# Expert tiles of a fused transformer block taken in three phases, and work reordered on every engine

## What was changed

- The table of tiles is made in three steps: 9 tiles from batches 0 and 1 (`FIRST_TILES`), 8 more from batch 2, 22 from batch 3. The first 9 are loaded, and the first two turned, within batch 3 (step 12). The first tile's products stand ahead of the last values product and the output product of batch 3.
- The second norm, the choice and the ranks of batch 3 stand one or two tiles later (`LAST_...`).
- GpSimd's stores of rows are cut into pieces of one to eight and spread; its other work is reordered around them.
- VectorE's size and sign of the gates (`mod_gates`) for the first half stand within batch 1's q/k/v preparation; weight splits stand elsewhere.
- The reciprocal root of the norms of q and k takes 7 operations behind the first guess where it took 9, with other constants.
- At the start: batch 0's norm stands ahead of what needs beta and the gate columns, three modulation products come first where there were four, `wv` is loaded behind gamma and beta, the bias moves to VectorE, and the first scores wait for the first 128 keys alone.

```diff
...
-    HEAT_START = (4, 16, 8, 4)
+    HEAT_START = (2, 4, 14, 4, 4)
...
-    HEAT_STEPS = ((8, 9, 12, 13, 15), (6, 8, 12, 13), (6, 8, 12, 14), (2, 3, 6, 8, 10, 11, 12, 13, 14, 15))
-    LAST_CENTER, LAST_NORM, LAST_TURN, LAST_LOGIT, LAST_RANK = 0, 1, 2, 3, 5
-    MODS_FIRST = 4
+    HEAT_STEPS = ((8, 9, 12, 13, 15), (6, 8, 12, 13), (6, 8, 10, 12, 14), (2, 3, 6, 8, 10, 11, 12, 13, 14, 15))
+    TILE_STEP = 12
+    LAST_X1, LAST_CENTER, LAST_NORM, LAST_TURN, LAST_LOGIT, LAST_RANK = 1, 2, 3, 4, 5, 7
+    MODS_FIRST = 3
...
-            return (AV[:], R[:])[m % 2][:, k0 * P:k1 * P].rearrange("p (k q) -> p k q", q=P)
+            bank = R[:, (m + 3) * P:(m + 4) * P] if m < -1 else (AV[:], R[:])[m % 2][:, k0 * P:k1 * P]
...
+                use("h", 0)
                 use("bias")
                 use("weight")
-                use("h", 0)
...
-            sp.dma_start(wqk[:, 0:D], w_q).then_inc(s_wqkv, 16)
-            sp.dma_start(wqk[:, D:2 * D], w_k).then_inc(s_wqkv, 16)
-            sp.dma_start(wv[:], w_v).then_inc(s_wqkv, 16)
+            sp.dma_start(wqk[:, 0:D], w_q).then_inc(s_wqk, 16)
+            sp.dma_start(wqk[:, D:2 * D], w_k).then_inc(s_wqk, 16)
             with nc.allow_non_contiguous_dma(reason="small column loads"):
                 sp.dma_start(gam[:], gamma.rearrange("(d a) -> d a", a=1)).then_inc(s_affine, 16)
                 sp.dma_start(bet[:], beta.rearrange("(d a) -> d a", a=1)).then_inc(s_affine, 16)
+            sp.dma_start(wv[:], w_v).then_inc(s_wv, 16)
...
-            for b in range(B - 1):
+            for b in range(B - 2):
                 sp.wait_ge(x_stored[b], 16 * TOP * TT)
-            for j in range(EARLY):
+            for j in range(FIRST_TILES):
+                load(j)
+            sp.wait_ge(table_ready, 2)
+            sp.wait_ge(x_stored[B - 2], 16 * TOP * TT)
+            for j in range(FIRST_TILES, EARLY):
                 load(j)
...
-            sp.wait_ge(table_ready, 2)
+            sp.wait_ge(table_ready, 3)
...
-            pool.wait_ge(s_wqkv, 48)
+            norm(0, 0)
+            pool.wait_ge(s_wqk, 32)
             gate_products()
-            norm(0, 0)
+            pool.wait_ge(s_wv, 16)
             value_columns()
...
+            pool.wait_ge(mod_ready, 1)
+            pool.wait_ge(s_bo, 16)
+            g.tensor_tensor(gab[:], mod[:, :, 2], bo[:].unsqueeze(1).to_broadcast([P, B, D]),
+                            ALU.mult).then_inc(gab_ready, 1)
...
-            pool.wait_ge(mod_ready, 1)
-            pool.wait_ge(s_bo, 16)
-            g.tensor_tensor(gab[:], mod[:, :, 2], bo[:].unsqueeze(1).to_broadcast([P, B, D]),
-                            ALU.mult).then_inc(gab_ready, 1)
             gated(1)
+            weights(2)
+            pool.wait_ge(gab_ready, 1)
...
             norm(2, 0)
             norm(2, 1)
-            pool.wait_ge(gab_ready, 1)
-            residual(0)
...
-            gated(2)
-            norm(3, 0)
-            norm(3, 1)
             residual(1)
             weights(6)
+            norm(3, 0)
+            gated(2)
+            norm(3, 1)
...
-
-            store_rows(0, (0,))
+            store_rows(0, 0, 2)
+
             squares(3, 0)
             norm2(1)
             squares(3, 1)
             weights(8)
             second_rows(1)
+            store_rows(0, 2, 4)
             unit_qk(3)
             weights(9)
+            residual(2)
+            weights(10)
+            store_rows(0, 4, 5)
             gated(3)
-            store_rows(0, (1,))
-            residual(2)
-            store_rows(1, range(TOP))
-            weights(10)
+            store_rows(0, 5, 8)
             weights(11)
+            store_rows(1, 0, 4)
 
             norm2(2)
+            store_rows(1, 4, 8)
             second_rows(2)
             weights(12)
             weights(13)
-            store_rows(2, range(TOP))
             weights(14)
             weights(15)
             residual(3)
+            store_rows(2, 0, 8)
             pad_ids(NK * P, 2)
...
-            copy_mods(0, 2)
...
+            copy_mods(0, MODS_FIRST)
...
+                    if not more and s == TILE_STEP:
+                        turned(-3)
+                        turned(-2)
...
-                link(v.tensor_scalar(ss[:], ss[:], -0.5, None, ALU.mult))
-                for it in range(3):
-
-                    link(v.tensor_tensor(yt[:], yr[:], yr[:], ALU.mult))
-                    link(v.tensor_tensor(yt[:], yt[:], ss[:], ALU.mult))
-                    last = v.scalar_tensor_tensor(yr[:], yt[:], 1.5, yr[:], ALU.add, ALU.mult)
-                    if it < 2:
-                        link(last)
+                link(v.tensor_scalar(ss[:], ss[:], -2.0 / 9.0, None, ALU.mult))
+
+                link(v.tensor_tensor(yt[:], yr[:], yr[:], ALU.mult))
+                link(v.tensor_tensor(yt[:], yt[:], ss[:], ALU.mult))
+                link(v.scalar_tensor_tensor(yr[:], yt[:], 1.5, yr[:], ALU.add, ALU.mult))
+
+                link(v.tensor_tensor(yt[:], yr[:], yr[:], ALU.mult))
+                link(v.tensor_tensor(yt[:], yt[:], ss[:], ALU.mult))
+                link(v.scalar_tensor_tensor(yt[:], yt[:], 5.0 / 3.0, yt[:], ALU.add, ALU.mult))
...
-                v.tensor_copy(KA[:, i], r[:]).then_inc(ring_free, 1)
+                v.tensor_copy(KA[:, i, 0:P], r[:, 0:P]).then_inc(first_keys_ready, 1)
+                v.tensor_copy(KA[:, i, P:TT * P], r[:, P:TT * P]).then_inc(ring_free, 1)
...
-            def early_table():
-
-                link(v.tensor_copy(fulli[:], count[:]))
+            def tile_counts(last):
+
+                if last:
+                    v.tensor_tensor(paddr[:], count[:], ebase[:], ALU.add).then_inc(paddr_ready, 1)
+                    link(v.tensor_scalar(fulli[:], count[:], float(P - 1), None, ALU.add))
+                else:
+                    link(v.tensor_copy(fulli[:], count[:]))
                 link(v.tensor_scalar(fulli[:], fulli[:], 7, None, ALU.arith_shift_right))
                 link(v.tensor_copy(cum[:, 0], fulli[:]))
-                running_sum()
-                v.tensor_scalar(step8[:], cum[:, 0], -float(P), float(CAP), ALU.mult, ALU.add)
-                link(v.tensor_tensor(early[:, 0:E], cum[:, 3], cum[:, 0], ALU.subtract))
-                link(v.tensor_scalar(early[:, 0:E], early[:, 0:E], -1.0, float(EARLY), ALU.mult, ALU.add))
-                link(v.scalar_tensor_tensor(early[:, 0:E], early[:, 0:E], 0.0, cum[:, 0], ALU.max, ALU.min))
-                find_tiles(0, EARLY)
-                v.tensor_copy(xaddr[:, 0:EARLY], found[:, 1, 0:EARLY]).then_inc(table_ready, 1)
-
-            def late_counts():
-
-                v.tensor_tensor(paddr[:], count[:], ebase[:], ALU.add).then_inc(paddr_ready, 1)
-                link(v.tensor_scalar(fulli[:], count[:], float(P - 1), None, ALU.add))
-                link(v.tensor_scalar(fulli[:], fulli[:], 7, None, ALU.arith_shift_right))
-                link(v.tensor_copy(cum[:, 0], fulli[:]))
-                link(v.tensor_tensor(cum[:, 0], cum[:, 0], early[:, 0:E], ALU.subtract))
-                link(v.tensor_tensor(step8[:], early[:, 1:E + 1], early[:, 0:E], ALU.subtract))
+                link(v.tensor_tensor(cum[:, 0], cum[:, 0], taken[:, 0:E], ALU.subtract))
+                link(v.tensor_tensor(step8[:], taken[:, 1:E + 1], taken[:, 0:E], ALU.subtract))
                 link(v.tensor_tensor(step8[:], step8[:], cum[:, 0], ALU.subtract))
                 link(v.tensor_scalar(step8[:], step8[:], float(P), float(CAP), ALU.mult, ALU.add))
 
-            def late_table():
-
-                find_tiles(EARLY, LATE)
-                link(v.tensor_scalar(first[:], early[:, 0:1], float(P), None, ALU.mult))
-                v.tensor_scalar(xaddr[:, EARLY:SLOTS], found[:, 1, 0:LATE], first[:, 0:1], None, ALU.add
+            def tile_table(j0, n):
+
+                find_tiles(j0, n)
+                link(v.tensor_scalar(first[:], taken[:, 0:1], float(P), None, ALU.mult))
+                v.tensor_scalar(xaddr[:, j0:j0 + n], found[:, 1, 0:n], first[:, 0:1], None, ALU.add
                                 ).then_inc(table_ready, 1)
+
+            def take_tiles(n):
+
+                link(v.tensor_tensor(taking[:], cum[:, 3], cum[:, 0], ALU.subtract))
+                link(v.tensor_scalar(taking[:], taking[:], -1.0, float(n), ALU.mult, ALU.add))
+                link(v.scalar_tensor_tensor(taking[:], taking[:], 0.0, cum[:, 0], ALU.max, ALU.min))
+                link(v.tensor_tensor(taken[:, 0:E], taken[:, 0:E], taking[:], ALU.add))
...
+            norms_center(0)
+            norms_h(0)
...
             gate_columns()
-            norms_center(0)
-            norms_h(0)
...
             prep_rn(0)
-            prep_dots(0)
             rn = yr[:].rearrange("p (t g) -> p t g", t=TT)
...
+            prep_dots(0)
             moments(st, mv, ve, var_ready)
+            prep_lo(0, 0)
+            prep_lo(0, 1)
             prep_gates(0)
...
             prep_qkv(1, 0)
```

(186 more changed lines are left out.)

13 lines of the change are left out of this document (5 added, 8 removed).

## What the kernel has to compute

```python
mod = (silu(c) @ wmod).reshape(4, 6, 1, 128)
sa, ca, ga, sb, cb, gb = (mod[:, i] for i in range(6))
ga, gb = ((2 * (g >= 0) - 1) * maximum(abs(g), 0.25) for g in (ga, gb))
h = layernorm(x) * (1 + ca) + sa                 # x: 4 batches x 512 rows x 128
# attention, 16 heads of 8
xn = layernorm(h, gamma, beta)
q, k, v = heads(xn @ w_q), heads(xn @ w_k), heads(h @ w_v)
q, k = l2_normalize(q), l2_normalize(k)
m = 0.5 + 0.5 * tanh((q @ k.T - 0.27) * 15)
m = m * (0.25 + 0.75 * sigmoid(q @ g_q))[:, None] * (0.25 + 0.75 * sigmoid(k @ g_k))[None]
x = x + ga * (merge(m @ v) @ w_o + b_o)
# mixture of 8 experts, 2 for each row, width 344
h = layernorm(x) * (1 + cb) + sb
w, idx = top_k(h @ Ws + bs, 2); w = softmax(w)
y = sum over the two: w * ((silu(h @ Wg[e]) * (h @ Wu[e])) @ Wd[e])
x = x + gb * y
```

## The kernel as it stood

| What | us |
|---|---|
| median of 3 executions (290.98 to 295.14) | 291.47 |
| profiled execution, and its span | 291.03, 289.3 |
| busy PE, DVE, ACT, POOL | 241.9, 186.3, 181.8, 137.7 |
| tanh on ACT, 128 of them: busy, mean, idle ahead of them (nearly all of it for scores, 17.5) | 121.5, 1.043, 17.6 |
| tanh busy in the 5 us from 50, 55, 85, 105, 115, 125, 155 | 2.59, 3.41, 2.99, 2.73, 3.48, 2.97, 2.66 |
| PE busy from 220 to 270 | 49.75 |

### One profiled run, no edit

The page is one execution under the profiler, slowest core; times in us unless marked ns, Lnnn a source line. Parts: engine busy times, 40 slices in busy tenths (PEclk is TensorE's granted clock), DMA queues, the critical chain, the costliest instruction groups (busy, mean ns, idle before and its releaser), DMA issues.

```text
span 289.3 us, 6015 instructions
## 1 busy us (share of the span) xinstructions
PE 241.9 (84%) x1654; PEld 140.0 (48%) x1665; DVE 186.3 (64%) x643; ACT 181.8 (63%) x305; POOL 137.7 (48%) x183
## 2 busy tenths in 40 slices
PE   2897998799999879999995995798999999999500
PEld 1453332233334213333331321798899999999400
DVE  6687849787896697966542771677845454545146
ACT  2552889698898957887986994334545454545100
POOL 6304544516343267346875176133777444444500
PEclk9999999799999999997999999799999999999855
DMA  4330346033443345003534211221324322110183
GB/s 121 126 99 19 93 103 168 3 92 101 124 124 86 95 105 146 24 24 94 148 94 105 67 49 40 64 69 55 103 79 117 97 69 68 48 36 29 45 313 122
DMA packets 25687, 25.79 MB, mean 89 GB/s; under 512 B 6152, under 2 KB 18504, under 8 KB 25656
## 3 DMA queue, kind: packets, MB, share of 16 engines
q1 hardware_dynamic: 21704, 19.62, 25.0%
q0 software_dynamic: 2272, 4.72, 5.1%
q10 hardware_dynamic: 1680, 1.07, 1.2%
HBM read 10.75 MB, written 6.78 MB: 61 GB/s over the span
## 4 chain that ended last, share of the span: by engine, by line
PE 40%; DVE 26%; issue 12%; POOL 11%; DMA 6%; ACT 2%; SPq 1%; DVEq 0%; POOLq 0%; ACTq 0%
PE S L1569 8%; POOL xrows L627 6%; PE AV L1556 3%; PE AV L1426 3%; PE S L1537 3%; PE R L1368 3%; PE R L1556 3%; PE S L1538 2%; PE S L1539 2%; PE S L1540 2%; PE S L1542 2%; DMA bet<-in_L_attn_beta 2%; PE S L1541 2%; DVE h2x L1050 2%; PE R L1358 2%
## 5 line engine op out<-in xcount | busy, mean ns | idle before, releaser
L800 ACT ACTIVATE tanh<-S 128x1024 f32<-128x1024 f32 x128 | 121.5, 1043 | 17.6 <-PE S L1413 17.5
L1426 PE MATMUL AV<-tanh,gvz 128*32 128x512 f32 x512 | 71.4, 619 | 4.5 <-POOL wul L552 1.8
L704 POOL DMA_INDIRECT yrows<-proj,qkT x39 | 37.3, 957 | 34.9 <-DVE proj L1332 31.1
L826 ACT ACTIVATE sg<-S 128x344 f32<-128x344 f32 x39 | 17.8, 457 | 43.0 <-PE S L1542 43.0
L1413 PEld LDWEIGHTS S<-QA,KA 32*128 32x128 f32 x256 | 13.9, 184 | 57.9 <-ACT tanh L800 35.2
L1323 DVE SCALAR_TENSOR_TENSOR hid<-sg,qkT,S 128x344 f32<-128x344 f32 x39 | 22.3, 572 | 29.9 <-ACT sg L826 29.5
L627 POOL DMA_INDIRECT xrows<-h2x,addr x32 | 31.5, 984 | 14.0 <-issue 8.8
L1413 PE MATMUL S<-QA,KA 32*128 32x512 f32 x256 | 35.8, 501 | 1.8 <-ACT tanh L800 0.9
L1569 PE MATMUL S<-wd,hidT 128*128 (+1 forms) x234 | 32.6, 275 | 0.0
L1569 PEld LDWEIGHTS S<-wd,hidT 128*128 128x128 f32 (+1 forms) x234 | 29.2, 191 | 0.2 <-issue 0.2
L1426 PEld LDWEIGHTS AV<-tanh,gvz 128*32 128x32 f32 x512 | 11.0, 109 | 19.8 <-issue 9.9
(11 more groups left out here) (232 smaller groups left out, 455.9 us busy)
## 6 DMA issues: line engine op xcount, KB each, us to landing
QA<-qkT SPq DMA_DIRECT2D x60, 64.0 KB, 2.1
KA<-qkT SPq DMA_DIRECT2D x60, 64.0 KB, 2.1
qkT<-xrows SPq DMA_DIRECT2D x39, 66.0 KB, 1.8
wraw<-in_L_ffn_Wg SPq DMA_DIRECT2D x8, 172.0 KB, 3.1
wraw<-in_L_ffn_Wu SPq DMA_DIRECT2D x8, 172.0 KB, 2.3
xin<-in_L_attn_x SPq DMA_DIRECT2D x4, 256.0 KB, 6.0
wd<-in_L_ffn_Wd SPq DMA_DIRECT2D x8, 128.0 KB
room<-yrows SPq DMA_DIRECT2D x4, 256.0 KB, 4.6
```

Source lines behind the costliest of these rows:

```text
L704: pool.indirect_dma_start(yrows, bass.IndirectOffsetOnAxis(ap=xg.bitcast(I32)[:, j % XRING, D:D + 1], axis=0), yv[:, j % YRING], None).the ...
L800: a.activation(tanh[:, n % 4], S[:, n % SPAIRS], ACT.Tanh, bias=-THRESHOLD * SHARPNESS, scale=SHARPNESS).then_inc(tanh_ready, 1)
L1426: last = mm(AV[32 * lane:32 * lane + 32, :], gvz[:, kt, i, lane], tanh[:, n % 4, lane % 2], start=s == 0, stop=s == STEPS - 1)
```

## Timing with the edit

The edit saved 3.0% of the run time.

The changed kernel takes 284.02 us (median of 4 runs, 282.26 to 285.15) where the kernel before took 292.4 us (4 runs): 0.9697 of it, interval 0.9604 to 0.979, so 3.0% faster. In the first measurement the kernel before stood at 291.47. The profiled execution took 282.26 us, with a span of 280.5.

What follows compares the result with a forecast made beforehand. Bound by small operations up to the first tanh, then ScalarE's tanh wherever scores are ready, then TensorE in the tiles. Join 4.5, start 2.8 and between batches 5 sum to 12.3 us: 291.5 becomes 279, range 273.5 to 284.5.

Steps and rivals of the forecast that it cites:

- The start: Ahead of the first tanh: earlier centering, a shorter root, and dots and key copy off the path win 2.8 us.
- The centering moved ahead of beta: At the start, batch 0's centering waits while beta comes in between; put ahead of it, about 1.5 us are won.
- The root, two operations shorter: At the start, two operations fewer in the reciprocal root give 0.6 us.
- The dots and the split key copy: At the start, the dots and a smaller key copy off the path give some 0.7 us.
- The join: From last tanh to tiles: products start near the last tanh, values and output products behind; about 4.5 of 6.9 us won.
- Between batches: From first to last tanh: gate sizes, batch 2's second root and the shorter root give 5.7 us, taken as 5.
- The gap that the gate sizes made in batch 0: VectorE's gate sizes hold batch 1's operands at 50 us; moved into waits, they give about 3 us.
- batch 2's second root: It stands behind eight stores while tanh idles about 2.3 us; four stores fewer ahead give about 1.7 us.
- waits of all kinds: Between batches, some gain was expected to turn into other waits, so 5 us were taken of 5.7.
- the shorter root: Between batches, the shorter root gives 1 us more over two batches.
- the strongest way to the other side: New 3.7 us table and moved stores hold the choice, rank blocks TensorE, tiles wait: 293 us; slower had chance 0.02.

Runs made afterwards that it cites:

- second run of the changed kernel: The changed kernel measured again without an edit, beside other kernels on one chip: 284.06 us, 0.9688 of the kernel before.

## Afterwards

### Why the prediction was right about the direction, and wrong about the work between batches

**The main cause.** The kernel got 3.0% faster (284.0 against 292.4 us, ratio 0.9604 to 0.979) by work put earlier in the lists ahead of the tiles and a shorter root there, not mainly by the three phases. Undoing the phases alone, with all else of the change kept, gave 285.5 us where the changed kernel took 284.1 and the kernel before 293.8 on the same chip: the other moves together brought 8.3 of 9.7 us. How these divide among them is read from the traces below; of them only GpSimd's root of batch 3 was put back alone. The phases won 3.6 us at the join of attention and tiles (the first silu came 1.44 us behind the last tanh, and 5.08 without them), and lost 3.3 in batch 3, since the table that they need there stood on VectorE ahead of the choice of batch 2, for which TensorE stood still. With that table moved behind the choice, the kernel took 280.6 us: 3.5 us below the changed kernel and 4.9 below the one without the phases.

**The start: right in its sum, by terms that made up for each other.** It was put at 2.8 us; the first tanh came at 26.49 in place of 29.27 us, 2.78 earlier. The centering moved ahead of beta began 2.3 us earlier, but only 0.9 of that was left when the root of q and k began (17.96 in place of 18.90 us), where 1.5 was forecast. The root, two operations shorter, gave 0.65 where 0.6 was forecast. The dots and the split key copy gave 1.2 where 0.7 was forecast.

**The join: right in its mechanism, a little small.** The forecast was that products start near the last tanh, that the values and output products (1.1 and about 1.7 us) follow them, and that 4.5 us of 6.9 are won; by these terms it is 4.1. The first silu came 1.45 us behind the last tanh where it came 8.58 behind it, 7.1 won; the 39 tiles took 85.19 us from first to last silu where they took 83.03, 2.2 lost; net 5.0. The loss is what was forecast to follow: the values product took 1.07 us and the output product 1.05. It was smaller than forecast, as the output product ran at TensorE's lower clock in the kernel before (1.94 us, granted clock 0.51 from 181.0 to 184.5 us). In the second run of the changed kernel the tiles took 86.25 us, and TensorE waited 1.0 us for a row tile whose load stood behind SyncE's eight stores of padding rows; that wait was not foreseen, and the first trace has none.

**Between batches: the step that failed.** The prediction put 5 us on the work from the first tanh to the last. It came to 0.95 us (2.78 ahead at the first tanh, 3.73 at the end of the last). Two errors hide in it, and they are of opposite sign:

- Up to step 8 of batch 3 the change won 9.1 us there, where 5.7 had been counted. The gap that the gate sizes made in batch 0 went as foreseen (2.4 us won at that step, where 3 were forecast; a part of it is the clock, as the four turns there took 1.10 us at the lower level where they take 0.67), but 1.7 us of the start's gain were given back in the steps ahead of it. 2.3 us came where batch 2's second root had been late; 1.7 were foreseen. 2.95 us came from the end of batch 1 to step 2 of batch 2, and were not in the sum. One candidate for them, GpSimd's root ahead of the gated values, was put back alone: VectorE waited 2.81 us again and step 2 came only 0.55 us later. Which of the other moves brought the rest stays open. Another 1.9 us came in small pieces, 0.7 in batch 1 and 1.2 in batch 2, where 1 was forecast from the shorter root; no run separates them. And 1.3 us at step 13 of batch 2 are no merit of the change: before, TensorE's granted clock averaged 0.83 from 130 to 135 us.
- From step 8 on, 8.2 us were lost again. The prediction had the chain, as the strongest way to the other side: the new table holds the choice, and the rank blocks TensorE. It gave it no place in the likeliest case; only 0.7 us were taken off for waits of all kinds. The table was put at 3.7 us; it stood on VectorE for 5.2 us (146.50 to 151.72), 3.4 of them after the logits were there. TensorE waited 5.98 us at the rank of batch 2, and its clock fell to the lower level meanwhile, so that the next steps were slow as well.

**What the 6 us are made of.** The wait was 6.15 us in the second run of the changed kernel. Moving the table behind the choice took it to 2.7 us. Moving VectorE's last two weight splits as well took it to nothing. The splits themselves are 0.34 us each; the rest is GpSimd, which takes up their second half and the residual just then: with the table moved, four small operations took 2.87 us together beside it, and 0.64 us with GpSimd quiet. VectorE's pair of comparisons of 128x32 took 1.01 us where it takes 0.29 otherwise, and the sum behind it 1.14 where it takes 0.19; both ended 0.05 to 0.15 us behind the end of the GpSimd operation beside them (155.30 and 156.58 us). The Trainium skill, page "SBUF — State Buffer", section "Who interferes with whom", states that the two engines share a pair of ports under an exclusive lock, and that a VectorE instruction with two SBUF inputs contends with a GpSimd instruction that reads SBUF. By that rule the short operation waits for the long one and isn't merely slowed; the trace agrees, as the ends show. In the kernel with the splits moved, casts and a scalar operation of 128x8 with one input were held as well: 0.85 to 1.20 us where they take 0.17, each to within 0.03 us of the end of a GpSimd operation.

**That it was a place in a list and not work too much** was shown from the other side: with VectorE and GpSimd untouched and only TensorE's rank product asked for three steps later, the wait was gone and the last tanh ended at 169.8 us where it ended at 174.4. The whole took 281.8 us where the kernel before took 292.3; 1.3 us of the gain were lost again at the join.

**The sum.** 2.8 from the start, 9.1 between batches, less 8.2 at the rank, 7.1 at the join, less 2.2 in the tiles: 8.7 before rounding, and the spans differ by 8.8 us (289.3 and 280.5). Predicted were 12.3, and 279 us. The measured 284.0 lies at the upper edge of the range of 273.5 to 284.5, and it does so by luck: without the 3.4 us that came up to step 8 beyond the 5.7 counted, the sum would give some 287 us (an estimate, 284.0 + 3.4). With the table and the splits moved, 279.7 us were measured on a chip on which the kernel before took 292.3.

### What to carry to other kernels

Work that is moved up to feed a later stage has to go into a list; before it is credited, ask what stands behind it there and which in-order engine asks for that next. Here a table of small operations held the choice up by 3.4 us, which cost ScalarE, the engine that sets the pace there, most of what the early tiles won, and moving the table behind the choice gave 3.5 us back. A way to the other side that can be read from the lists also needs its share in the sum. And an idle time that returns is no cost by itself: 2.8 us on VectorE came back, and 0.55 us of it reached the tanh.

### What the runs showed of the hardware that was not expected

TensorE's clock adds to a long wait. Windows of the changed kernel behind the rank; the columns are the stretch, its length, the busy time of PE, PEld, DVE, ACT and POOL, the granted clock, and the share and rate of DMA:

```profile
155.00:160.00 5.00, 2.44 (x15) 0.66 (x15) 4.08 (x20) 0.45 (x1) 1.85 (x3) 0.59 0.31 67
160.00:165.00 5.00, 5.00 (x31) 1.05 (x28) 4.48 (x22) 3.68 (x4) 3.78 (x5) 0.72 0.32 82
```

Cut more finely, the same trace shows when it fell:

```profile
151.58:155.90 4.32, 0.00 (x0) 0.00 (x0) 4.11 (x22) 2.24 (x4) 2.42 (x3) 1.00 0.17 36
155.90:157.00 1.10, 0.00 (x0) 0.00 (x0) 1.03 (x3) 0.00 (x0) 0.68 (x1) 0.52 0.25 61
```

TensorE had stood still for 4.3 us when the clock fell from 2.4 to 1.2 GHz, and it stayed there into the next steps: a values product of eight matmuls took 1.94 us and, at the higher level, 1.07. In the kernel with the table behind the choice, where TensorE waited 2.68 us, the clock of 155 to 160 us was 1.00. In the kernel with one table of 17 tiles in place of the phases, behind a wait of the same 2.68 us, it was 0.62 (the second line), and the steps lost 7.26 - 6.09 = 1.2 us more between steps 8 and 10. So the length of the wait alone did not decide it.

```profile
155.00:160.00 5.00, 4.09 (x33) 1.21 (x37) 4.26 (x27) 2.77 (x4) 0.00 (x0) 1.00 0.01 3
155.00:160.00 5.00, 3.55 (x20) 0.96 (x24) 3.97 (x26) 1.60 (x2) 1.54 (x3) 0.62 0.01 3
```

The clock also fell without a long wait ahead of it. In the kernel with the table moved it went to 0.50 at 89.6 us, though TensorE had been busy for 4.42 of the 4.60 us before:

```profile
85.00:88.00 3.00, 2.82 (x22) 1.37 (x20) 2.13 (x11) 2.83 (x4) 0.95 (x2) 1.00 0.34 100
88.00:89.60 1.60, 1.60 (x16) 0.70 (x16) 1.53 (x8) 1.43 (x2) 1.60 (x3) 1.00 0.38 100
89.60:93.00 3.40, 3.40 (x17) 0.60 (x13) 3.19 (x23) 1.94 (x2) 2.21 (x7) 0.50 0.31 78
```

From 90 to 95 us it was 0.70 there, and 0.67 in the kernel with the root moved. The changed kernel, whose lists up to there are those of the kernel with the table moved, had 1.00 in both of its traces. After the stretch at the lower clock all later steps came 1.3 us later. But two traces of one kernel differ as much: in its second trace the changed kernel had 0.50 from 27.6 to 34.4 us, and its step 7 of batch 0 came at 45.18 us where it was 43.80 in the first. One trace against one other can't settle a difference of that size.
